# A ring of 34 half blocks, a reordered last attention turn and drain, earlier rounding of weights, and two transpose banks in a fused attention and mixture-of-experts kernel

## The chip, the cores and the metric

The kernel runs on one core of a Trainium2 chip. The metric is the device time of one execution in microseconds (us).

## What is computed

The input `x` has 32 × 256 tokens of width 128, all in float32. The reference, cut to what matters:

```python
# 16 heads of 8; the feature map has no softmax over the sequence
q_prime = exp(q/sqrt(8) @ R - 0.5*|q/sqrt(8)|^2)          # k_prime likewise
kv  = einsum('bhnd,bhne->bhde', k_prime, v)
out = einsum('bhnd,bhde,bhn->bhne', q_prime, kv, 1/(sum(q_prime) + 1e-8))
x = layernorm(x + out @ Wo.T + bo)
# mixture of 8 experts, inner width 256, the two best of each token
probs = softmax(x @ router_w.T); weights, indices = top_k(probs, 2)
weights = weights / (weights.sum(-1) + 1e-6)
h = silu(gate) * up                                       # gate, up = split(x @ w13[e])
x = layernorm(x + sum over the two experts of weight * (h @ w2[e]))
```

## The kernel before, in words

The sums over tokens run over one batch row of 256 tokens. The kernel has three stages.

**Attention turns.** The 8192 tokens are 16 groups of 512 (`GT` = 4 tiles of 128). Turn `i` of every engine's program works on group `i + 1` (transposes of x), `i` (projections, features), `i - 1` (keys and values, attention), `i - 2` (output projection, residual, router, places) and `i - 3` (layer norm, weights of the two experts, scatter): `stage_a_turns`, line 468, runs turns 0 to 15. In each turn ScalarE also copies one half of one expert's `w13` into a rounded `w13_hi` (`round_weights`, L656), and VectorE subtracts it to get `w13_lo` (L1057); products with these weights and with x are made of three matmuls on rounded parts. Each token gets a row number in two tables in DRAM: `lower_rows`, sorted by the lower of its two experts, and `upper_rows`, by the higher. GpSimd writes its normalised row with four numbers of payload into `lower_rows` by an indirect DMA, four a group (`scatter`, L605); it needs the slot (`pick_slots`), the payload (`payload`, L925) and ScalarE's row (`rows_out`, L668).

**Lower visit.** The rows are taken in 44 blocks: 26 pairs of 256 rows (`PAIRS`) and 18 singles of 128, 70 half blocks in all (`SUBS`). Which expert a block belongs to is in a table made on VectorE. The first 16 blocks (`EARLY`) take only rows of the first 11 groups, whose table is made in turn 13 (`early_step`); all others need all groups' rows and the late table (`late_step`, 18 steps, two to a block). SyncE loads a block into the ring `blk_in`, 14 places of a half block each (`load_block`, L499): half block `s` lies in place `s % 14`, and its load waits until GpSimd has stored half block `s - 14`. TensorE transposes it into bank `X_BANK` (`xT_blk`, L1430), ScalarE rounds that (`round_x`, L661), VectorE takes the low part (`xT_copy`, L857), TensorE makes gate and up (`up`, 12 matmuls L1446 for a pair, 3 for a single L1453), ScalarE applies silu (L749), VectorE multiplies (`gate_up`, L1244, L1246), TensorE applies `w2` (`down`, L1608, 8 matmuls for a pair) into bank `Y_BANK`, and VectorE weighs and adds (`weigh_lower`, L1254). For each pair ScalarE first copies the expert's weights into fixed places, `now_hi` and `now_lo` (`weights_in`, L764 and L765). GpSimd stores each half block into `upper_rows` with the row numbers of the second expert (`store_lower`, L625).

**Upper visit.** The same over `upper_rows`; then the second layer norm (VectorE, `inverse_std`, with its steps spread over the blocks), ScalarE's `finish_sub` (L815) and GpSimd's indirect store of each half block to `out` (L644).

**Order around the change.** Every engine's order is written out by hand. After turn 15 each has a drain in which the attention work left over from groups 13 to 15 alternates with the first blocks of the lower visit. TensorE: transposes of block 0, `keys_back(15)`, `output_rows(14)`, block 1's transposes, `key_values(15)`, `up` of block 0, and so on. VectorE: `variance(13)`, `xT_copy(0, 0)`, `residual(14)` ...; the payloads of groups 14 and 15 come behind `lower_step(5)`. GpSimd: the scatter of group 13, stores of half blocks 0 to 3 and 4 to 9 with two `inverse_std` between, the scatters of groups 14 and 15, then stores 10 to 69. SyncE: loads of blocks 0 to 15 with 14 fill DMAs among the last seven, then a wait for all scatters and the late table, then the blocks from 16 on. `LEAD` = 2: TensorE transposes block `j + 2` behind `up` of block `j`.

The upper visit's first six loads wait for all half blocks that their rows can come from (`stores_need`), the next for all 70 stores.

## Time and profile before

| | us |
|---|---|
| median of 3 runs | 427.98 (426.56 to 429.19) |
| the profiled execution, its own time | 428.47 |
| its span, first to last instruction | 426.7 |
| TensorE, VectorE, ScalarE, GpSimd busy in the span | 370.5, 323.4, 306.3, 231.6 |
| mean granted clock of TensorE, share of full speed | 0.965 |

In a row of the chain of waits the columns are start, duration, and what ran; in a timeline row they are start, duration, engine, line, operation, output <- inputs, shape, count, and in square brackets the idle time of the engine before it and what ended it. PE is TensorE's matmuls, PEld its weight loads, DVE VectorE, ACT ScalarE, POOL GpSimd, SPq SyncE's queue. The names in rows are the program's with numbers left out; views of the norm's buffers over `w13_s` show as `w_s`, and the weights in `now_hi` and `now_lo` as `xT_hi` and `xT_lo`, in whose place they lie.

### The profile page before, as it was taken

Reading aid. Unit: us, or ns where it says so; the run is one execution under the profiler, and the core shown is the slowest. Engines: PE = TensorE matmul, PEld = TensorE weight load, DVE = VectorE, ACT = ScalarE, POOL = GpSimd, SP = SyncE. Lnnn points to the kernel's source line nnn. Section 1 sums busy time; section 2 is a strip of 40 time slices with the busy share of each in tenths; the row PEclk is TensorE's granted clock in tenths of the full one; section 3 lists DMA queues with packets and bytes.
Section 4 is the critical chain, followed back from the end, with each engine's and each line's share of the span. In section 5 each row is a group of like instructions: output and inputs, shape, how many; then the busy total and the mean of one; then the engine's idle time right before and its main releaser. Section 6 shows DMA issues by size and latency. Waiting matters only on the chain.

```text
span 426.7 us, 9720 instructions
## 1 busy us (share of the span) xinstructions
PE 370.5 (87%) x2624; PEld 321.5 (75%) x2624; DVE 323.4 (76%) x1647; ACT 306.3 (72%) x682; POOL 231.6 (54%) x251
## 2 busy tenths in 40 slices
PE   3899999999999999778666999999799999999940
PEld 2678888887788877677666999877689999977730
DVE  3547999999999999877562865655489998998980
ACT  3477888887888878776753787465488999977740
POOL 5000555555555545556476676755503757777772
PEclk9999999999999999998896999999999999999975
DMA  7296411111111114003536456552734545553110
GB/s 291 85 320 216 116 52 57 53 50 52 51 52 51 51 51 115 28 27 102 151 99 185 135 138 171 155 139 80 203 97 127 150 137 152 150 152 101 38 49 2
DMA packets 39971, 47.26 MB, mean 111 GB/s; under 512 B 5667, under 2 KB 35238, under 8 KB 39664
## 3 DMA queue, kind: packets, MB, share of 16 engines
q1 hardware_dynamic: 32272, 28.80, 25.1%
q0 software_dynamic: 7648, 17.85, 11.9%
q8 instruction: 23, 0.38, 0.4%
q14 instruction: 28, 0.23, 0.2%
HBM read 26.18 MB, written 20.84 MB: 110 GB/s over the span
## 4 chain that ended last, share of the span: by engine, by line
PE 44%; DVE 30%; POOL 9%; ACT 7%; issue 6%; DMA 1%; POOLq 0%; ACTq 0%; DVEq 0%; SPq 0%
PE bank L1608 13%; PE bank L1446 12%; PE bank L1453 5%; POOL rstd L598 4%; PE bank L1430 3%; DVE stats L867 3%; POOL lower_rows L605 3%; DVE attn L965 3%; PE bank L1412 2%; PE bank L1593 2%; PE bank L1562 2%; DVE idx L939 2%; DVE zrec L962 2%; DVE k_sq_lo L1034 2%; ACT attnT L684 2%
## 5 line engine op out<-in xcount | busy, mean ns | idle before, releaser
L605 POOL DMA_INDIRECT lower_rows<-rows_now x64 | 68.5, 1071 | 59.5 <-ACT rows_now L668 44.2
L644 POOL DMA_INDIRECT out<-w_s,to_token x70 | 68.5, 979 | 44.3 <-ACT w_s L815 17.1
L625 POOL DMA_INDIRECT upper_rows<-blk_in x70 | 67.3, 961 | 37.7 <-DVE blk_in L1254 27.9
L749 ACT ACTIVATE silu_g<-bank 128x512 f32<-128x512 f32 (+1 forms) x88 | 44.5, 505 | 32.7 <-PE bank L1453 18.9
L1446 PE MATMUL bank<-blk_xT_hi,xT_hi 128*128 128x256 f32 x208 | 64.3, 309 | 0.0
L1608 PE MATMUL bank<-w_s,hidden 128*128 x416 | 59.9, 289 | 3.4 <-DVE w_s L1320 1.3
L1446 PE MATMUL bank<-blk_xT_hi,xT_lo 128*128 128x256 f32 x208 | 59.6, 286 | 0.0
L1446 PE MATMUL bank<-blk_xT_lo,xT_hi 128*128 128x256 f32 x208 | 59.5, 286 | 0.0
L1608 PEld LDWEIGHTS bank<-w_s,hidden 128*128 128x128 f32 x416 | 52.6, 199 | 8.6 <-issue 8.0
L1244 DVE TENSOR_TENSOR hidden<-silu_g,bank 128x512 f32<-128x512 f32 x52 | 35.7, 686 | 26.7 <-PE bank L1446 16.2
L661 ACT ACTIVATE blk_xT_hi<-bank 128x256 fp32r<-128x256 f32 (+1 forms) x88 | 29.5, 336 | 23.7 <-PE bank L1430 23.3
L598 POOL TENSOR_TENSOR rstd<-var_eps,minus_half 128x4 f32<-128x4 f32 x16 | 21.4, 1338 | 45.7 <-DVE var_eps L875 45.7
L1430 PE MATMUL bank<-ident,blk_in 128*128 128x128 f32 x140 | 30.3, 277 | 17.0 <-DVE blk_xT_lo L857 9.6
L1446 PEld LDWEIGHTS bank<-blk_xT_hi,xT_hi 128*128 128x128 f32 x208 | 40.8, 196 | 0.2 <-issue 0.2
L1446 PEld LDWEIGHTS bank<-blk_xT_lo,xT_hi 128*128 128x128 f32 x208 | 40.8, 196 | 0.0
L1446 PEld LDWEIGHTS bank<-blk_xT_hi,xT_lo 128*128 128x128 f32 x208 | 40.4, 194 | 0.0
L857 DVE TENSOR_TENSOR blk_xT_lo<-bank,blk_xT_hi 128x256 fp32r<-128x256 f32 (+1 forms) x88 | 31.5, 358 | 8.7 <-ACT blk_xT_hi L661 8.7
L815 ACT ACTIVATE w_s<-w_s 128x128 f32<-128x128 f32 x70 | 30.2, 486 | 6.3 <-DVE w_s L1373 6.3
L1430 PEld LDWEIGHTS bank<-ident,blk_in 128*128 128x128 f32 x140 | 17.5, 141 | 22.2 <-issue 13.4
L764 ACT ACTIVATE xT_hi<-w_hi 128x512 fp32r x52 | 32.8, 630 | 1.9 <-issue 0.9
L765 ACT ACTIVATE xT_lo<-w_lo 128x512 fp32r x52 | 32.1, 618 | 0.0
L1412 PE MATMUL bank<-xT_hi,proj_hi 128*128 128x512 f32 x64 | 29.9, 467 | 0.0
(270 smaller groups left out, 997.1 us busy)
## 6 DMA issues: line engine op xcount, KB each, us to landing
blk_in<-upper_rows SPq DMA_DIRECT2D x26, 260.0 KB, 3.2
x_in<-in_x SPq DMA_DIRECT2D x16, 256.0 KB
x_all<-in_x SPq DMA_DIRECT2D x16, 256.0 KB, 5.9
blk_in<-lower_rows SPq DMA_DIRECT2D x26, 132.0 KB, 2.7
blk_in<-upper_rows SPq DMA_DIRECT2D x18, 130.0 KB, 2.3
w_s<-in_w SPq DMA_DIRECT2D x1, 2048.0 KB, 9.6
upper_rows<-fill_upper SPq DMA_DIRECT2D x13, 130.0 KB, 4.3
blk_in<-lower_rows SPq DMA_DIRECT2D x18, 66.0 KB, 2.5
```

The costliest lines, as they stand in the source:

```text
L598: nc.gpsimd.tensor_tensor(rstd[:, :], var_eps[:, :], minus_half[:, :], ALU.pow).then_inc(pl_rstd, 1)
L605: pool.indirect_dma_start(out=lower_rows[:, :], out_offset=bass.IndirectOffsetOnAxis(ap=rows_now[:, d % 2, t, SLOT_NOW:SLOT_NOW + 1].bitca ...
L625: pool.indirect_dma_start(out=upper_rows[:, :], out_offset=bass.IndirectOffsetOnAxis(ap=blk_in[:, s % RING, SLOT:SLOT + 1].bitcast(U32), a ...
L644: pool.indirect_dma_start(out=out_rows_v[:, :], out_offset=bass.IndirectOffsetOnAxis(ap=to_token[:, s:s + 1], axis=0), in_=out_rows[:, s % ...
L749: nc.scalar.activation(silu_g[:, p, 0:wide], B[GATE_BANKS[p]][:, 0:wide], ACT.Silu).then_inc(d_silu, 1)
L764: nc.scalar.activation(now_hi[:, j % 2, :], w13_hi[:, bass.ds(e, 1), :].rearrange("p a i -> p (a i)"), ACT.Copy)
L765: nc.scalar.activation(now_lo[:, j % 2, :], w13_lo[:, bass.ds(e, 1), :].rearrange("p a i -> p (a i)"), ACT.Copy).then_inc(ac_w, 1)
L1244: nc.vector.tensor_tensor(hidden[:, p, :], silu_g[:, p, :], B[UP_BANKS[p]][:, :], ALU.mult).then_inc(d_mul, 1)
L1412: mm = nc.tensor.matmul(B[bank][:, :], weights[:, which, :], moving[:, par, :], start=(p == 0), stop=(stop and p == 2))
L1430: mm = nc.tensor.transpose(B[X_BANK][:, h * P:(h + 1) * P], blk_in[:, u + h, 0:DIM], ident[:, :])
L1446: mm = nc.tensor.matmul(B[bank][:, c * PAIR:(c + 1) * PAIR], weights[:, p, cols], rows[:, p, :], start=(n == 0), stop=(n == 2))
L1608: mm = nc.tensor.matmul(B[Y_BANK][:, h * P:(h + 1) * P], lhsT, w2_s[:, bass.ds(e, 1), c, :].rearrange("p a d -> p (a d)"), start=(c == 0), ...
```

## The change

- `RING` becomes 34. Places 0 to 13 are `blk_in` as before; places 14 to 33 (`blk_more`) lie in `x_all`, the attention's copy of x, over the tiles of groups 0 to 10. The first load therefore waits for `dv_res >= 11`. The semaphores of loads and stores are one for two places (`LANES` = 17). Half block `s` of visit `v` lies at `(70 v + s) % 34`. The sums of the upper visit keep their own ring of 14 (`SUMS`).
- The 14 fills are issued behind the 16 early loads.
- The weights are rounded by two tables of how many halves a turn takes: ScalarE 4, 4, 5, 1, 1, 1 in turns 0 to 5, VectorE 4, 4, 2 and then 1 a turn in turns 3 to 8.
- Turn 15 is written out (`last_turn`) on TensorE, ScalarE and VectorE, and the drain is written in another order.
- GpSimd does the `inverse_std` of groups 12 and 13 ahead of their scatters, and stores half blocks 4 to 13, four more, before the scatters of groups 14 and 15.
- Transposes use banks 0 and 5 in turn from block 7 on, `down` banks 6 and 7 from block 9 on; TensorE then waits for the copy, or the weighing, of the block before the last.
- `late_step` 0 and 1 move from `lower_step(5)` to `lower_step(6)`, and the rest with them; the payload of group 14 comes behind `lower_step(7)`, that of group 15 behind `lower_step(8)`.
- `weights_in` from block 2 on waits for `d_h` of the block before the last.

The core of the diff:

```diff
-RING = 14
+RING = 34
+RING_A = 14
+SUMS = 14
-X_BANK, Y_BANK = 0, 6
+X_BANKS, Y_BANKS = (0, 5), (6, 7)
+TWO_X, TWO_Y = 7, 9
+HI_HALVES = ((2, 2), (3, 1), (4, 1), (0, 1), (0, 1), (0, 1))
+LO_HALVES = ((2, 2), (3, 1), (1, 1)) + ((0, 1),) * 6
...
+def slot(v, s):
+    return (v * SUBS + s) % RING
...
+        over_x_all = x_all[:, :, :].rearrange("p t d -> p (t d)")
+        blk_more = over_x_all[:, 0:(RING - RING_A) * ROW2].rearrange("p (u r) -> p u r", r=ROW2)
...
-            straight(0, GROUPS)
+            straight(0, GROUPS - 1)
...
# SyncE
                 if v == 0 and s >= RING:
-                    for h in range(n):
-                        sp.wait_ge(blk_stored[u + h], 16 * (s // RING))
+                    sp.wait_ge(blk_stored[u // 2], 2 * 16 * (s // RING))
                 if v == 1 and s < RING:
-                    for h in range(n):
-                        sp.wait_ge(blk_stored[u + h], 16 * (SUBS // RING))
+                    sp.wait_ge(blk_stored[u // 2], 16 * stores_of(u // 2))
...
+            sp.wait_ge(dv_res, EARLY_GROUPS)
             load_blocks(0, 0, 9)
+            load_blocks(0, 9, EARLY)
+            sp.wait_ge(fill_ready, 1)
...
# GpSimd
+            inverse_std(GROUPS - 4)
             inverse_std(GROUPS - 3)
+            scatter(GROUPS - 4)
             scatter(GROUPS - 3)
             inverse_std(GROUPS - 2)
             store_lower(0, 4)
             inverse_std(GROUPS - 1)
-            store_lower(4, 10)
+            store_lower(4, 14)
             scatter(GROUPS - 2)
             scatter(GROUPS - 1)
-            store_lower(10, SUBS)
+            store_lower(14, SUBS)
...
# ScalarE, last_turn
+                keys_out(b)
+                query_squares(a)
+                key_squares(a)
+                act.wait_ge(pe_fk, a)
+                act.wait_ge(w13_l, 2 * EXPERTS)
+                act.wait_ge(table_ready, 1)
+                weights_in(0, 0)
+                exp_gaps(d)
+                rows_out(d)
+                values_out(a, par)
+                query_features(a)
+                key_features(a)
...
# ScalarE, drain
             round_x(0, 0)
             keys_out(GROUPS - 1)
+            attention_out(GROUPS - 2)
             act.wait_ge(pe_fk, GROUPS)
-            weights_in(0, 0)
+            weights_in(0, 1)
+            exp_gaps(GROUPS - 3)
             round_x(0, 1)
-            exp_gaps(GROUPS - 3)
-            weights_in(0, 1)
+            rows_out(GROUPS - 3)
             silu(0, 0)
-            rows_out(GROUPS - 3)
             round_x(0, 2)
             weights_in(0, 2)
-            step(0, 1)
+            silu(0, 1)
+            weights_in(0, 3)
+            silu(0, 2)
+            round_x(0, 3)
             attention_out(GROUPS - 1)
-            step(0, 2)
+            round_x(0, 4)
+            weights_in(0, 4)
+            step(0, 3)
             act.wait_ge(dv_norm, GROUPS - 1)
             rows_out(GROUPS - 2)
-            step(0, 3)
             step(0, 4)
+            step(0, 5)
             act.wait_ge(dv_norm, GROUPS)
             rows_out(GROUPS - 1)
+            step(0, 6)
             nc.scalar.activation(exp_late[:, :, :, :], gap_late[:, :, :, :], ACT.Exp).then_inc(ac_exp8, 1)
...
# VectorE, last_turn and the new drain
+                variance(d)
+                low_queries(a)
+                residual(c)
+                shift_and_gaps(d, gap8_norm[:, :, :])
+                mask_kv(b)
+                variance(c)
+                low_keys(a)
+                dve.wait_ge(ac_exp8, d + 1)
+                weights_of(d, exp8[:, :, :])
+                payload(d)
+                attend(b)
+                xT_copy(0, 0)
+                largest(c)
+                choose(c)
...
             shift_and_gaps(d - 2, gap8_norm[:, :, :])
+            take_places(c - 2)
             xT_copy(0, 1)
+            pick_slots(c - 2)
+            mask_kv(c)
...
+            lower_step(6, True)
+            lower_step(7, True)
             dve.wait_ge(ac_exp8, GROUPS - 1)
+            late_weights(d - 1)
+            lower_step(8, True)
+            late_weights(d)
+            for j in range(9, BLOCKS + LEAD):
                 lower_step(j, True)
...
# TensorE, drain
             up(0, 0, experts[0, 0])
+            xT_blk(0, 1)
+            places(GROUPS - 3)
+            key_values(GROUPS - 1, (GROUPS - 1) % 2)
+            output_rows(GROUPS - 2)
+            pe.wait_ge(dv_kv, GROUPS)
+            up(0, 1, experts[0, 1])
             xT_blk(0, 2)
             expert_of(0, 2)
+            attention(GROUPS - 1, last_att_halves)
+            pe.wait_ge(w2_in, 16)
+            down(0, 0, experts.pop((0, 0)))
+            up(0, 2, experts[0, 2])
             xT_blk(0, 3)
             expert_of(0, 3)
+            attention_back(GROUPS - 1, 5)
+            down(0, 1, experts.pop((0, 1)))
+            up(0, 3, experts[0, 3])
+            xT_blk(0, 4)
+            expert_of(0, 4)
             places(GROUPS - 2)
+            down(0, 2, experts.pop((0, 2)))
             output_rows(GROUPS - 1)
+            xT_blk(0, 5)
+            expert_of(0, 5)
+            step(0, 4)
+            step(0, 5)
             places(GROUPS - 1)
+            for j in range(6, BLOCKS):
                 step(0, j)
```

## Rows read from the trace of the kernel before

**Rows 1.** Busy time by stretch: stretch, its length, busy (count) of each engine, clock, DMA share, GB/s.
```profile
core 0: us, PE busy (x) PEld busy (x) DVE busy (x) ACT busy (x) POOL busy (x), PEclk, DMA share, GB/s
20.00:181.00 161.00, 151.60 (x1063) 126.72 (x1062) 140.57 (x795) 129.66 (x271) 76.31 (x66) 1.00 0.28 87
176.00:210.40 34.40, 25.57 (x195) 23.79 (x194) 24.80 (x143) 26.51 (x52) 17.54 (x18) 0.93 0.22 67
...
228.00:232.80 4.80, 4.63 (x22) 4.37 (x21) 1.39 (x5) 2.13 (x4) 3.51 (x5) 0.50 0.68 187
235.00:268.00 33.00, 32.08 (x270) 31.01 (x269) 22.25 (x65) 26.06 (x49) 23.70 (x25) 1.00 0.55 150
...
322.00:370.00 48.00, 47.07 (x396) 45.60 (x395) 43.49 (x235) 45.31 (x102) 29.03 (x30) 1.00 0.51 141
```

**Rows 2.** The chain of waits through one attention turn, 90 to 101 us.
```profile
90.23 0.77 DVE attn L965 x2
...
100.45 0.42 DVE attn L965
```

**Rows 3.** The chain of waits in the lower visit's pairs.
```profile
264.12 1.42 PE bank L1446 x12
265.55 0.22 PE bank L1430 x2
265.76 0.89 PE bank L1608 x8
266.66 1.45 PE bank L1446 x12
```

**Rows 4.** Timeline of TensorE from block 0 to block 12.
```profile
179.24 0.35 PE L1446 MATMUL bank<-blk_xT_hi,xT_hi 128*128 128x256 f32 x1
...
207.89 0.41 PE L1430 MATMUL bank<-ident,blk_in 128*128 128x128 f32 x2 [3.13 <-DVE blk_xT_lo L857]
...
227.58 0.69 PE L1430 MATMUL bank<-ident,blk_in 128*128 128x128 f32 x2 [6.87 <-DMA blk_in<-lower_rows]
...
233.86 0.36 PE L1446 MATMUL bank<-blk_xT_hi,xT_hi 128*128 128x256 f32 x1
```

**Rows 5.** Timeline of GpSimd: first and last of the eight scatters.
```profile
210.88 0.96 POOL L605 DMA_INDIRECT lower_rows<-rows_now  x1 [0.30 <-issue]
...
219.72 0.96 POOL L605 DMA_INDIRECT lower_rows<-rows_now  x1 [0.30 <-issue]
```

**Rows 6.** The chain of waits from the store to block 12's load.
```profile
222.25 2.61 DMA upper_rows<-blk_in
...
225.06 2.48 DMA blk_in<-lower_rows
```

**Rows 7.** Timeline of TensorE and VectorE in the same turn.
```profile
91.04 0.66 PE L1562 MATMUL bank<-ident,attn 128*128 128x128 f32 x4 [0.47 <-DVE attn L965]
...
92.67 0.43 DVE L1057 TENSOR_TENSOR w_lo<-w_s,w_hi 128x256 fp32r<-128x256 f32 x1 [0.35 <-ACT w_hi L656]
...
94.48 0.68 DVE L1002 TENSOR_TENSOR q_sq_lo<-q_sq,q_sq_hi 128x512 fp32r<-128x512 f32 x1
95.08 0.75 DVE L886 TENSOR_TENSOR resid<-bank,x_all 128x256 f32<-128x256 f32 x2
```

**Rows 8.** Waits over the whole span: total us, times, longest; both lie in the first turns.
```profile
ACT v_ext L708 <- PE bank L1529: 6.4, 3, 2.5
...
DVE den L958 <- PE bank L1540: 2.1, 2, 1.7
```

**Rows 9.** DMA issues: KB, us from issue to landing; the one of `w13`.
```profile
w_s<-in_w SPq DMA_DIRECT2D x1, 2048.0 KB, 9.6
```

**Rows 10.** Timelines of VectorE and ScalarE before the last scatters.
```profile
203.07 1.28 ACT L799 ACT_TABLE_LOAD   x1
204.36 0.26 ACT L799 ACTIVATE exp_late<-gap_late 128x64 f32<-128x64 f32 x1
...
206.56 0.69 DVE L1244 TENSOR_TENSOR hidden<-silu_g,bank 128x512 f32<-128x512 f32 x1 [4.65 <-ACT silu_g L749]
...
210.27 0.16 DVE L926 TENSOR_TENSOR rows_now<-share,w_first 128x4 f32<-128x4 f32 x1
```

**Rows 11.** Timeline of TensorE where the upper visit begins.
```profile
306.85 0.41 PE L1430 MATMUL bank<-ident,blk_in 128*128 128x128 f32 x2 [1.02 <-DVE blk_xT_lo L857]
```

**Rows 12.** Timeline of GpSimd: 17th and 70th of the stores to `out`.
```profile
349.05 0.98 POOL L644 DMA_INDIRECT out<-w_s,to_token  x1 [3.28 <-ACT w_s L815]
...
418.65 0.98 POOL L644 DMA_INDIRECT out<-w_s,to_token  x1 [0.30 <-issue]
```

481 lines of the change are left out of this document (263 added, 218 removed).

## Prediction

> **What bounds the kernel now.** I read the busy times by stretch first, then the chain of waits, then the engines' timelines around the places where the chain leaves TensorE. The kernel has three stages. In the attention turns (to 181 us) TensorE and VectorE are both near full, 151.6 and 140.6 of 161 us [rows 1], and one turn takes 10.22 us, from the start of `attn` at 90.23 to the next at 100.45 [rows 2]. In the lower visit's pairs TensorE alone is full, 32.1 of 33 us [rows 1]: 12 matmuls, 8 matmuls and 2 transposes, 1.42 + 0.89 + 0.22 = 2.53 us for a pair [rows 3]. In the upper visit TensorE is full again, with ScalarE and VectorE close behind it [rows 1].
> Between the first two stages TensorE waits. Block 0's matmuls start at 179.24, block 12's only at 233.86; twelve pairs at 2.53 need 30.4 us, and I estimate 6 more for the attention work left over, so about 18 of the 54.6 us are waits or a slow clock [rows 4]. The largest waits are 3.13 us before the transposes of block 8, for VectorE's copy, and 6.87 us before those of block 12, for a load [rows 4]. Block 12 sits in half blocks 24 and 25, which in a ring of 14 are the places of 10 and 11. GpSimd stores those two only after the eight scatters of groups 14 and 15, which run at 1.265 us each from 210.88 to 220.68 [rows 5]. From the start of that store to TensorE's transposes it is 222.25 to 227.58, 5.33 us: 2.61 for the store to land, 2.48 for the load and 0.24 between [rows 6].
>
> **Weights rounded early.** In a late turn VectorE waits 0.35 us for `w_hi` and spends 92.67 to 93.10 on `w_lo` [rows 7]. From turn 9 on both go: the statistics could start 0.78 us earlier. They don't bring all of it, because two other things are then late. The low part of `q_sq`, at 94.48 now, needs ScalarE's rounding, which gains only the 0.4 us of the `w_hi` copy; and the residual at 95.08 [rows 7] needs the output matmuls, which end shortly before it and depend on `attn`, not on `w_lo`. TensorE idles 0.47 us a turn before the transposes of `attn` [rows 7], and that is the ceiling. I take 0.35 to 0.4 for the seven ends of turns 9 to 15, 0.3 for turns 6 to 8 (only the waiting and ScalarE's copy go) and 0.1 for turns 3 to 5: 2.6 + 0.9 + 0.3, about 4 us (bounds 0 and 13 × 0.47 = 6). The copies added to turns 0 to 2 are 10 on ScalarE and 7 on VectorE, each about 0.4 us. Nine of the ten stand just before `v_ext`, where ScalarE idles 6.4 us in the first three turns, at most 2.5 at once; VectorE idles 1.7 us before the first `den` [rows 8]. I charge nothing; without that cover they'd cost 3 us. The weights' load is issued at 2.3 us and lands 9.6 later [rows 9], before ScalarE's new wait at 16.
>
> **The drain.** So the last turn begins 4 us earlier. In it `variance(13)` and the first block's copy go ahead of `largest` and `choose`, the first expert's weights are copied before the exponentials, and `up(0, 0)` follows at about 171 instead of 179.2. From there I laid each engine's new order out by hand with the durations of the trace (VectorE: residual 1.0, variance 1.5, choosing 1.5, weights and payload 1.1, attend 1.65, a block's three operations 1.5; ScalarE: 1.9 a block, 1.55 a group's rows). VectorE comes out so: `attend(14)` ends at 170.1, `choose(13)` 171.9, block 1's copy 174.0, `mask_kv(15)` 174.9, payload 13 176.0, residual 14 177.0, block 0's product 177.7, `attend(15)` 179.7, product 1 180.4, `choose(14)` 182.4, product 2 183.4, variance 14 186.8, product 3 187.4, residual 15 189.8, product 4 192.9 (it waits for ScalarE's rows of group 14), variance 15 195.3, product 5 195.9, `choose(15)` 197.8, product 6 201.4, product 7 206.2 (table loads). `up` of block 1 comes at 175 (181.8 before), block 4 at 187 (197.5), block 6 at 198 (203.1). The lead shrinks, since VectorE and ScalarE must still do all leftovers of groups 13 to 15; VectorE is busy 24.8 us of 34.4 between 176 and 210.4 [rows 1].
> The point that matters is when the scatters of groups 14 and 15 can run. Payload 15 was ready at 210.43 [rows 10]. It now stands behind three more block steps (1.5 us plus two table steps of some 0.3 to 0.8): 3 × 2.2 to 2.5, about 7 us later, less the 4 us of the turns, less part of the 9.6 us in which VectorE had no work there; I get 211.6, and payload 14 at 208.4. GpSimd has four more stores before the scatters, 4 × 1.265 = 5.1 us, of which the last wait for block 6; they end at about 210. So the eight scatters run from about 210 to 220, where they ran before. Bounds: 206 (all idle time recovered) and 216 (none, and one more step like that of block 5, whose product VectorE awaited 4.6 us [rows 10]).
> ScalarE's two table loads around `exp_late` are 1.28 us each, and the next activation follows at once, 204.36 behind 203.07 + 1.28 [rows 10]. They stand between blocks 6 and 7 now, as they stood between 4 and 5. The Trainium skill, "ScalarE: Activation LUTs", section "What ACT_TABLE_LOAD costs", puts a drain of about 1.38 us beside each load; by that the pair would cost 5.3 instead of 2.6 us and payload 14 would be some 2.7 us later. The rows show no such gap here, and the sum goes by the rows.
>
> **Ring of 34.** The first 16 pairs now load while attention runs. What block 12 was before, the first block behind the scatters, is now block 16, because its rows need all groups. It doesn't wait for a store, but the scatter takes the store's place: last scatter begun at 219 to 220, plus 5.33 us, 224.5 to 225.5 at TensorE. TensorE wants it at 221 to 223 and still waits 2 to 4 us. So at the same instant, 225.5 against 227.58, it is four pairs further: 4 × 2.53 + 2.1 = **12.2 us**. With the bounds of the scatters, 206 and 216, this is 10.1 + 2.1 + 4 = 16 (then TensorE's own work limits it) and 6.2.
> Behind that the wider ring costs nothing: block 17 + k waits for stores 2k and 2k + 1, done 10 us or more before. The 14 fills are issued in one run (about 0.5 us each, 7 us) behind the early loads; only loads that wait for the scatters are queued behind them. The added wait for `dv_res` is met in turn 12, a turn before the table; those for `dv_logit` and `dv_place` are met 3 us and more before. `up` of block 1 now waits for `mask_kv(15)` on VectorE; that is in the 175 above, and behind it on TensorE stand the last attention and `down` of block 0. No row shows 16 loads in flight at once; the stretch they fall in has a DMA share of 0.28 [rows 1], so I take 0, between 0 and the 2 us by which an upper load lands later than a short one, and no block is waiting for them.
>
> **Two transpose banks, two output banks.** From block 12's matmuls to block 24's, 233.86 to 266.66, twelve steps take 32.8 us instead of 30.4 [rows 3, 4]; part is waiting for the weighing of the block before. I take **1.0** of the 2.4. At the boundary of the visits TensorE idles 1.02 us before the second transposes of the upper visit, for VectorE's copy of the first [rows 11]: **0.8**. In the upper visit's pairs 396 matmuls, 18 pairs of 22, fill 48 us: 2.67 a pair against 2.53. ScalarE is busy 45.3 of the 48 [rows 1], so at most 0.14 a pair, 26 × 0.14 = 3.6 us, could go. But GpSimd issues its last 54 row stores from 349.05 to 418.65 at 1.283 us, 68.0 of 69.6 us [rows 12]: later than that only 1.6 us is free. I take **0.6**. All three lie between 0 and the 2.4, 1.0 and 3.6 us named; below 0 I see nothing, since the banks add no instruction.
>
> **Sum.** 12.2 + 1.0 + 0.8 + 0.6 = 14.6 us; the 4 us of the turns are inside the 12.2, being spent in the drain. The profiled execution took 428.47 us (span 426.7 and 1.8 around it), which gives 413.9; the median of the runs shown is 0.5 below it, so **413.4 us**.
>
> **Rivals.**
> A: the scatters slip. `payload(14)` and `(15)` stand behind `lower_step(7)` and `(8)`, and each of these waits for `silu`, which waits for TensorE. For it: one such wait was 4.6 us [rows 10]. Against: that was the table loads, counted once. If it recurs twice the scatters end at 227 and the gain falls by 6.3: **420 us**.
> B: GpSimd takes over. After the scatters it has 56 stores, 70.8 us, ending at 291 if back to back; TensorE's last block of the visit ends at about 291 too. The upper visit's seventh block needs all of them, 2.6 us for landing and about 3.7 for its load, and has 3 to 4 us of room. If each store were issued 0.1 us slower, all of that room and 2 us more would go: **416 us**. Nothing in the rows, 1.265 throughout, speaks for it.
> C, the slower side: TensorE's clock. After the wait of 6.87 us the granted clock is 0.50 for 4.8 us, the lower level, 1.2 GHz, and in them TensorE gets through 22 matmuls, one pair, instead of two [rows 1]. The new drain has gaps of 1 to 3 us at nearly each of blocks 1 to 8. If the clock stayed at the lower level there, TensorE would bound it: ten blocks × 2.3 = 23 us of cost against 14.6 of gain, **436 us**. It decides from seven blocks on. The Trainium skill, "TensorE: Matmul & The Clock Gate", section "HAM oscillation — how this bites in real kernels", tells of a kernel in which every burst behind a wait starts at the lower level. Against it: over the whole drain before, 176 to 210.4, with its gap of 3.13 us, the mean clock is 0.93 [rows 1].
> D: the change does little: the early loads are there but something in front of them, as the 4 us of turns lost to TensorE and the scatters 7 us late, leaves a gain under 4 us: **425 us**.
>
> **Chances.** Forecast 0.74, A 0.12, B 0.04, C 0.05, D 0.05. A measurement here tells about 1% (4.3 us) from no change: faster by more 0.89, within 0.06, slower 0.05. The forecast's own range by its bounds is 409 to 418; with A's end and B, leaving out C and D, 408.5 to 420.
>
> **What would show it.** Right: turns 9 to 14 at 9.8 to 9.9 us; `up` of block 0 near 171; no TensorE wait for a load before block 16, and that one at 224 to 227; scatters of 14 and 15 ending at 219 to 223; first upper block at 292 to 295; stores to `out` dense to the end. Wrong: turns still at 10.2; a load wait before block 16; payload 15 behind 216; clock rows at 0.5 for more than 10 us of the drain; GpSimd the releaser of the upper visit's first loads.

## The result, and the profile after

The kernel after takes 407.56 us (median of 4 runs, 405.79 to 409.88) against 427.27 for the kernel before (426.06 to 429.19): ratio 0.954, 95% interval 0.947 to 0.960. It is faster, by 19.7 us where 14.6 were forecast; 407.56 lies 0.9 us below the forecast's lower end of 408.5. The profiled execution has a span of 406.8 us. The page:

```profile
span 406.8 us, 9678 instructions
## 1 busy us (share of the span) xinstructions
PE 359.0 (88%) x2624; PEld 319.1 (78%) x2624; DVE 320.0 (79%) x1647; ACT 304.3 (75%) x682; POOL 226.5 (56%) x251
```

TensorE, VectorE and ScalarE execute as many instructions as before (2624, 1647 and 682). Of the 19.9 us by which the span is shorter, 8.4 were idle time of TensorE; the other 11.5 are busy time, 370.5 to 359.0. The records of neighbouring matmuls overlap, so matmuls that start further apart, or run at the lower clock, also cover more time: in the 17 steps between the lower visit's singles, 170 matmuls cover 27.72 us before and 24.82 after. Stretches of the kernel after, with the columns of [rows 1]:

```profile
176.00:210.40 34.40, 28.31 (x215) 26.57 (x215) 24.45 (x126) 25.39 (x49) 18.82 (x20) 0.90 0.27 84
198.00:204.00 6.00, 5.50 (x30) 5.50 (x31) 3.23 (x17) 3.99 (x9) 4.48 (x6) 0.50 0.26 94
...
224.60:232.00 7.40, 5.51 (x33) 4.98 (x32) 4.10 (x17) 3.09 (x7) 5.57 (x7) 0.77 0.84 231
235.00:255.00 20.00, 20.00 (x176) 20.00 (x175) 12.98 (x32) 17.08 (x32) 15.12 (x17) 1.00 0.62 169
303.00:351.00 48.00, 48.00 (x419) 48.00 (x418) 45.33 (x245) 46.70 (x108) 30.32 (x31) 1.00 0.59 180
```

The lower pairs and the upper ones now fill TensorE to the last tenth of a microsecond: 419 matmuls in 48 us where [rows 1] has 396. In the drain it is busy 28.3 of 34.4 us instead of 25.6. The chain of waits through a turn, answering to [rows 2, 7], and the next turn's `attn` on VectorE's timeline:

```profile
89.72 0.77 DVE attn L1053 x2
...
90.53 0.65 PE bank L1685 x4
91.19 0.53 PE bank L1634 x4
```

```profile
99.59 0.75 DVE L1053 TENSOR_TENSOR attn<-bank,zrec 128x256 f32<-128x256 f32 x2
```

A turn takes 99.59 − 89.72 = 9.87 us, and TensorE starts on `attn` at once: the 0.47 us of idle time of [rows 7] are gone. TensorE's timeline at the marks of [rows 4], and behind them the first and last single of the lower visit (L1586), the first block of the upper visit and the transposes of its seventh:

```profile
172.05 0.36 PE L1579 MATMUL bank<-blk_xT_hi,xT_hi 128*128 128x256 f32 x1 [0.27 <-issue]
...
198.50 0.23 PE L1614 MATMUL bank<-chosen,before 128*128 128x64 bf16 x1 [2.62 <-DVE chosen L1036]
...
227.70 0.53 PE L1563 MATMUL bank<-ident,x_all 128*128 128x128 f32 x2 [1.83 <-DMA x_all<-lower_rows]
...
233.14 0.36 PE L1579 MATMUL bank<-blk_xT_hi,xT_hi 128*128 128x256 f32 x1
...
258.25 0.48 PE L1586 MATMUL bank<-w_hi,blk_xT_hi 128*128 x1
...
283.07 0.48 PE L1586 MATMUL bank<-w_hi,blk_xT_hi 128*128 x1
...
288.08 0.38 PE L1579 MATMUL bank<-blk_xT_hi,xT_hi 128*128 128x256 f32 x1 [0.18 <-DVE blk_xT_lo L945]
...
300.25 0.44 PE L1563 MATMUL bank<-ident,x_all 128*128 128x128 f32 x2 [1.25 <-DMA x_all<-upper_rows]
```

233.14 is block 16, whose transposes at 227.70 are the first for which TensorE waits for a load; its matmuls start 0.7 us ahead of the instant at which block 12's did before (233.86). In the kernel before the same marks are 179.24 for block 0, 307.02 for the upper visit's first block, and for block 16 and the first and last single:

```profile
244.98 0.36 PE L1446 MATMUL bank<-blk_xT_hi,xT_hi 128*128 128x256 f32 x1
...
271.29 0.48 PE L1453 MATMUL bank<-w_hi,blk_xT_hi 128*128 x1
...
300.81 0.48 PE L1453 MATMUL bank<-w_hi,blk_xT_hi 128*128 x1
```

The chain of waits from the last scatter to block 16, answering to [rows 5, 6]:

```profile
220.33 3.21 DMA lower_rows<-rows_now
...
223.69 1.16 SPq L529
...
225.01 2.64 DMA x_all<-lower_rows
...
227.70 0.53 PE bank L1563 x2
```

And from the last of the lower stores to the upper visit's seventh block:

```profile
291.14 4.58 DMA upper_rows<-blk_in
...
295.74 1.47 SPq L529
...
297.39 2.82 DMA x_all<-upper_rows
...
300.25 0.44 PE bank L1563 x2
```

L529 is the read of row numbers into registers of the queue's engine, ten of them in the first chain, seven in the second. GpSimd's timeline at the end, answering to [rows 12], has its 54 last stores back to back, each 1.283 us behind the one before; the last record of the waits is the DMA queue's engine waiting for TensorE at the end of the program:

```profile
329.21 0.98 POOL L689 DMA_INDIRECT out<-w_s,to_token  x1 [2.65 <-ACT w_s L902]
...
397.20 0.98 POOL L689 DMA_INDIRECT out<-w_s,to_token  x1 [0.31 <-issue]
```

```profile
SPq L157 <- PEq L157: 7.2, 1, 7.2
```

With these marks the difference divides as follows. Each entry is by how much the stretch became shorter than in the profiled execution before; "again" is a second profiled execution of the kernel after (its run is below). The kernel before was profiled once.

| stretch | after | again | forecast |
|---|---|---|---|
| to block 16 of the lower visit | 11.8 | 14.5 | 12.2 |
| blocks 16 to 25 | 1.2 | 1.2 | 1.0 |
| the 17 steps between lower singles | 4.7 | 4.7 | none |
| last single to the first upper block | 1.2 | 1.35 | 0.8 |
| from there to the 17th row stored to `out` | 0.9 | −2.3 | 0.6 |
| 17th to last store | 1.6 | 1.6 | in the 0.6 |
| last store to the end of the span | −1.55 | −1.55 | none |
| sum | 19.9 | 19.5 | 14.6 |

The forecast's 1.0 was for blocks 12 to 24. Two executions of one kernel differ by 2.7 us at block 16 and by 3.2 us from there to the 17th row, so these two entries are good to about 3 us; the others agree within 0.2. The largest entry that the forecast lacks is that of the singles: 29.52 us for 17 steps before, 24.82 after, 1.74 and 1.46 a step.

### The profile page after: what moved, and what is told of

It is laid out like the page before. It is cut to its first block, busy times and chain, and to the rows that moved or that the text cites. A ratio compares the mean times of both kernels' runs of the same rounds, so it can differ in the third digit from the quotient of the medians.

```text
span 406.8 us, 9678 instructions
## 1 busy us (share of the span) xinstructions
PE 359.0 (88%) x2624; PEld 319.1 (78%) x2624; DVE 320.0 (79%) x1647; ACT 304.3 (75%) x682; POOL 226.5 (56%) x251
## 4 chain that ended last, share of the span: by engine, by line
PE 32%; DVE 31%; ACT 14%; issue 7%; DMA 6%; POOL 5%; SPq 3%; POOLq 0%; ACTq 0%; DVEq 0%
PE bank L1579 9%; PE bank L1778 7%; PE bank L1542 3%; PE bank L1586 3%; DMA x_in<-in_x 2%; DVE attn L1053 2%; DVE idx L1027 2%; DVE resid L974 2%; ACT w_s L902 2%; PE bank L1563 2%; PE bank L1685 2%; SPq L494 2%; ACT q_sq L735 2%; DVE zrec L1050 2%; DVE k_sq_lo L1089 2%
## 5 line engine op out<-in xcount | busy, mean ns | idle before, releaser
L845 ACT ACTIVATE silu_g<-bank 128x512 f32<-128x512 f32 (+1 forms) x88 | 44.6, 507 | 21.2 <-PE bank L1586 14.5
L1778 PE MATMUL bank<-w_s,hidden 128*128 x416 | 57.8, 283 | 2.6 <-DVE blk_in L1370 1.2
L641 POOL TENSOR_TENSOR rstd<-var_eps,minus_half 128x4 f32<-128x4 f32 x16 | 17.0, 1064 | 51.4 <-DVE var_eps L963 47.5
L668 POOL DMA_INDIRECT upper_rows<-x_all x40 | 38.4, 960 | 12.2 <-issue 9.1
L668 POOL DMA_INDIRECT upper_rows<-blk_in x30 | 29.0, 965 | 10.3 <-issue 6.0
L714 ACT ACTIVATE rows_now<-resid,shift,rstd 128x128 f32<-128x128 f32 x64 | 26.2, 479 | 4.1 <-DVE gap_late L987 4.1
```

The costliest lines, as they stand in the source:

```text
L668: pool.indirect_dma_start(out=upper_rows[:, :], out_offset=bass.IndirectOffsetOnAxis(ap=row_at(slot(0, s), SLOT, SLOT + 1).bitcast(U32), a ...
L845: nc.scalar.activation(silu_g[:, p, 0:wide], B[GATE_BANKS[p]][:, 0:wide], ACT.Silu).then_inc(d_silu, 1)
L1778: mm = nc.tensor.matmul(B[y_bank(J)][:, h * P:(h + 1) * P], lhsT, w2_s[:, bass.ds(e, 1), c, :].rearrange("p a d -> p (a d)"), start=(c == ...
```

## The experiments

Each kernel was timed beside the kernel before. "Steps" are 17 single steps of the lower visit; "16", "upper" and "row 17" are the starts of block 16's matmuls, of the upper visit's first and of the 17th store to `out` in the profiled execution. In `norm4` and `best` the 17th row lies within a burst of stores, and the gap comes at the 29th.

| run | median us | ratio (95%) | 16 | steps | upper | row 17 | span |
|---|---|---|---|---|---|---|---|
| before | 426.3 to 428.1 | 1 | 244.98 | 29.52 | 307.02 | 349.05 | 426.7 |
| after | 407.56 | 0.954 (0.947–0.960) | 233.14 | 24.82 | 288.08 | 329.21 | 406.8 |
| after_again | 406.84 | 0.952 (0.948–0.956) | 230.45 | 24.84 | 285.25 | 329.59 | 407.2 |
| one_x | 412.07 | 0.967 (0.964–0.971) | 230.07 | 28.78 | 289.06 | 330.61 | 409.1 |
| one_y | 411.81 | 0.966 (0.962–0.969) | 232.01 | 26.02 | 288.78 | 330.74 | 409.6 |
| one_xy | 415.19 | 0.974 (0.970–0.978) | 230.18 | 29.70 | 291.06 | 334.06 | 412.9 |
| before_banks | 417.51 | 0.979 (0.976–0.982) | 242.62 | 25.00 | 299.68 | 339.60 | 415.7 |
| one_x_number_first | 409.25 | 0.959 (0.956–0.962) | 232.74 | 26.07 | 289.04 | 329.56 | 407.6 |
| ring14 | 424.04 | 0.994 (0.991–0.996) | 249.77 | 24.96 | 306.86 | 346.77 | 422.7 |
| ring14_fills | 415.73 | 0.975 (0.971–0.978) | 239.59 | 24.95 | 297.64 | 337.57 | 413.5 |
| old_weights | 410.97 | 0.964 (0.961–0.968) | 236.11 | 24.92 | 290.99 | 330.93 | 408.5 |
| drain_alone | 430.05 | 1.006 (1.003–1.008) | 243.82 | 29.70 | 307.28 | 349.22 | 426.8 |
| scatter_first | 409.85 | 0.961 (0.958–0.965) | 228.98 | 24.92 | 287.58 | 330.24 | 407.8 |
| ring24 | 405.58 | 0.951 (0.948–0.954) | 230.22 | 24.80 | 285.03 | 326.33 | 403.1 |
| numbers_first | 404.87 | 0.950 (0.947–0.952) | 230.51 | 24.90 | 285.56 | 325.52 | 403.1 |
| norm4 | 406.92 | 0.953 (0.951–0.955) | 231.47 | 24.81 | 286.51 | 325.39 | 405.2 |
| best | 404.38 | 0.948 (0.946–0.949) | 228.69 | 24.83 | 284.36 | 323.38 | 403.2 |
| ring24_numbers | 404.10 | 0.947 (0.944–0.951) | 228.95 | 24.91 | 285.20 | 325.21 | 402.0 |

**One X bank.**

```diff
-TWO_X, TWO_Y = 7, 9
+TWO_X, TWO_Y = 999, 9
```

> The kernel after, with a single bank for the transposed rows (X) in the whole kernel; the two output banks (Y) stay. Theory: the step from one single to the next in the lower visit fell from 1.73 to 1.475 us because the transposes of the next block no longer wait for the low part of the block before in the one X bank. Then it is back at 1.7 or more here, 17 steps cost about 4.4 us, the boundary of the visits costs 1.0 more, and the load wait of 1.2 us at the upper visit's seventh block goes: 411 to 412.5 us against 407.6. Rival 1, the Y bank did it: single step 1.48, time within 1 us of after. Rival 2, the wide ring did it (loads no longer wait for stores): the same as rival 1. Rival 3, GpSimd hides it: singles at 1.73, but its row stores run back to back to 292 us anyway, and the time grows by under 2 us.

Measured: 412.07 us, 17 steps in 28.78 us, 4.0 more than with two banks. The step and the time came as the theory has them. The boundary did not grow (5.09 us against 5.01), and the wait at the seventh upper block shrank but did not go (that step and the next are 3.43 and 3.00 us instead of 4.39 and 2.54). All three rivals fall: the step is 1.69 us, and the time grew by 4.5.

**One Y bank.**

```diff
-TWO_X, TWO_Y = 7, 9
+TWO_X, TWO_Y = 7, 999
```

> The kernel after, with a single output bank (Y); the two X banks stay. Theory: the singles keep 1.48 us a step, the pairs of the lower visit lose at most 0.1 each (1 us), the upper visit's pairs as much: 408 to 410 us. Rival 1, the Y bank made the singles faster: 1.7 us a step, 411 to 412.5 us. Rival 2, the wide ring did it: within 0.5 us of after.

Measured: 411.81 us, above the range. The singles take 26.02, so 1.2 us of theirs are the Y bank's. The lower pairs lose nothing (25.11 us from block 16 to the first single, exactly as with two banks). The boundary costs 0.6 more, and the 54 last rows, which two banks let GpSimd store back to back, have gaps again: 69.2 us instead of 68.0. The time is rival 1's, its step is not: 1.53 us, where it has 1.7. I had sized the Y bank at 1 to 2; it is 4 to 5.

**One of each, all the rest of the change.**

```diff
-TWO_X, TWO_Y = 7, 9
+TWO_X, TWO_Y = 999, 999
```

> The kernel after, with one X bank and one Y bank, all else as it stands: ring, drain and weights alone. Theory: this is what the forecast's terms outside the banks make: 12.2 us of the ring and the drain; single step 1.73 or more, time 412 to 414 us. Rival (the wide ring made the singles faster): single step 1.48, time 408 to 410 us.

Measured: 415.19 us, ratio 0.974, a little above the range. The rest of the change thus gains 11.0 us (1 − 0.9743, times 427), and the banks on top of it 8.8 (0.9743 − 0.9538; give or take 3 us, by the two intervals). With single banks block 16 to the first single is 25.11 us as well, so what I had put down to the banks between blocks 12 and 24 was never theirs. It is the ring's: this stretch takes 25.1 to 25.2 us in every run with a ring of 24 or 34, with one bank or two, and 26.3 to 28.3 in every run with 14.

**The banks alone, in the kernel before.**

```diff
-X_BANK, Y_BANK = 0, 6
+X_BANKS, Y_BANKS = (0, 5), (6, 7)
+TWO_X, TWO_Y = 17, 17
...
                 if J > 0:
-                    pe.wait_ge(d_xTc, J)
+                    pe.wait_ge(d_xTc, J if J <= TWO_X else J - 1)
```

(and the same for the output banks, as in the kernel after.)

> The kernel before with two X and two Y banks from block 17 on, nothing else changed. Theory: the singles' step falls to 1.48 us here too, 4.4 us in the lower visit; 0.8 to 1.2 at the boundary and 1 in the pairs of both visits: 420 to 422 us against 427.3. Rival 1, the ring of 14 holds the singles back (a load that waits for a store): single step stays at 1.7, time 425 to 427 us. Rival 2, GpSimd's stores take over: single step 1.48, but a load wait of 2 us or more in the upper visit's first blocks: 423 to 425 us.

Measured: 417.51 us, ratio 0.979: 9.0 us by the banks alone (7.6 to 10.4), more than the theory's 5 to 7, and the same as they are worth on top of the rest. By the profiled executions it is 4.5 us in the 17 steps (25.00 us, with the ring of 14 too), 1.4 at the boundary (4.83), 2.1 from there to the 17th row, 1.6 from the 17th row to the last, and 0.9 lost ahead of the first single, 8.7 in all. The spans differ by 2.4 us more, but ahead of block 16, where this kernel still has one bank: that is the spread between executions. Both rivals fall.

**Why a bank costs 0.23 us a single.** In the kernel with one X bank TensorE's timeline shows the transposes of the next block (L1563), the transposes of `hidden` (L1760) behind them, and between them, unseen, the read of an expert's number:

```profile
262.61 0.27 PE L1563 MATMUL bank<-ident,x_all 128*128 128x128 f32 x1
263.01 0.41 PE L1760 MATMUL bank<-ident,hidden 128*128 128x128 f32 x2
...
264.51 0.27 PE L1563 MATMUL bank<-ident,x_all 128*128 128x128 f32 x1
264.62 0.38 PE L1760 MATMUL bank<-ident,hidden 128*128 128x128 f32 x2
...
265.99 0.27 PE L1563 MATMUL bank<-ident,x_all 128*128 128x128 f32 x1
266.38 0.41 PE L1760 MATMUL bank<-ident,hidden 128*128 128x128 f32 x2
```

Every other time 0.39 to 0.54 us lie between the two instead of 0.11. This edit reads the number before the transposes that may wait:

```diff
                 if j + LEAD < BLOCKS:
+                    expert_of(v, j + LEAD)
                     xT_blk(v, j + LEAD)
-                    expert_of(v, j + LEAD)
```

> The kernel with one X bank of the run before, and TensorE reads the expert number of block j + 2 ahead of that block's transposes, no longer behind them. In the kernel with one X bank a single takes 1.69 us (28.78 us for 17) against 1.46 with two (24.82). Theory: half of the 0.23 us is the wait for the bank itself, half is that the number's read stands behind the waiting transposes in TensorE's queue and then holds back the next instruction (the trace calls such idle time issue). Then 17 singles take 26.5 to 27.5 us here, and the time falls by 1.5 to 2.5 us against the one-bank kernel's 412.1. Rival: the wait for the bank is all of it; 28.5 to 29 us for 17 singles, the same time within 1 us.

Measured: 409.25 us, 17 steps in 26.07, a little better than the theory's range. It gives back 2.7 of the 4.0 us that the second bank saves, and the spacing is 0.10 to 0.14 throughout:

```profile
263.22 0.27 PE L1563 MATMUL bank<-ident,x_all 128*128 128x128 f32 x1
263.33 0.38 PE L1760 MATMUL bank<-ident,hidden 128*128 128x128 f32 x2
...
264.70 0.27 PE L1563 MATMUL bank<-ident,x_all 128*128 128x128 f32 x1
264.81 0.38 PE L1760 MATMUL bank<-ident,hidden 128*128 128x128 f32 x2
```

So two thirds of what the X bank cost the singles was the number's read standing behind the wait; the wait itself is the smaller part. The rival falls.

**The ring of 14 in the kernel after.**

```diff
-RING = 34
+RING = 14
...
-            if u < RING_A:
+            if u < RING_A or RING == RING_A:
```

(The constants of the stores needed are set for 14.)

> The kernel after with a ring of 14 half blocks in place of 34; drain, order of stores, weights and banks stay. Theory: blocks 12 and 13 need the stores of half blocks 10 to 13, which GpSimd now issues ahead of the scatters, so they come without a long wait; blocks 14 and 15 need half blocks 14 to 17, stored behind the scatters. So the first block behind the scatters is 14, two pairs earlier than in the kernel after: its transposes at 227 to 229, block 16's matmuls at 236 to 239 (after: 233.1, with one X bank 230.1). The loss of 5 to 6.5 us is smaller at the end, since 1.9 us of load waiting at the upper visit's seventh block goes: 410.5 to 413 us. Rival 1, the reordered stores did it all and the 20 more half blocks nothing: within 1 us of after. Rival 2, the ring did it all: block 12 waits to 225 or later, loss 10 us or more, 417 us or more.

Measured: 424.04 us. Block 14's transposes came at 227.25, as expected, but block 16's at 244.16, behind a wait of 9.67 us that I had not foreseen. The time is rival 2's, but not its cause, since block 12 did not wait to 225. The chain of waits:

```profile
224.72 3.13 DMA upper_rows<-blk_in
228.00 0.37 SPq L544
...
229.41 0.38 SPq L514
...
235.12 0.33 SPq L512
```

L544 is the load of block 15, L514 and L512 the fills, which the change had moved behind it. The next run puts them back:

```diff
-            load_blocks(0, 9, EARLY)
-            sp.wait_ge(fill_ready, 1)
...
+            for j in range(9, EARLY):
+                load_block(0, j, rows[j - 9])
...
+                if 9 <= j < 12:
+                    for e in range(1, EXPERTS)[3 * (j - 9):3 * (j - 8)]:
+                        fill(0, starts[e], e)
...
```

> The kernel with the ring of 14 of the run before, and the fourteen fills back where the kernel before had them: between the loads of blocks 9 to 14, no longer behind that of block 15. In the run before, block 14's transposes came at 227.25, as expected, but block 16's only at 244.16, and the trace shows the fills at 229 to 238 and block 16's load at 242. Theory: the fills stood in the queue behind loads that waited for stores, and the loads behind the scatters wait for the fills; with the fills in front, block 16's matmuls come at 237 to 240 instead of 249.8, and the time is 411 to 414 us instead of 424.0. Rival: the ring itself costs this much (block 16 waits for the stores of half blocks 18 and 19 whatever the fills do); block 16 at 245 or later, 419 us or more.

Measured: 415.73 us, 8.3 less, with block 16 at 239.59: the theory for the place of the loss is right, the time 1.7 above its range, since the blocks behind 16 keep waiting for stores (28.3 us to the first single instead of 25.1). The wider ring is worth 8.9 us (0.9747 − 0.9538; give or take 3 us). Fills behind the early loads cost 8.3 us with the ring of 14; with 34 the chain above leads from the last scatter to block 16 and shows no fill.

**The weights as before.**

```diff
-HI_HALVES = ((2, 2), (3, 1), (4, 1), (0, 1), (0, 1), (0, 1))
-LO_HALVES = ((2, 2), (3, 1), (1, 1)) + ((0, 1),) * 6
+HI_HALVES = ((0, 1),) * 14 + ((0, 2),)
+LO_HALVES = ((0, 1),) * 14 + ((0, 2),)
```

> The kernel after with the weights rounded as before, one half in each of the turns 0 to 14, and the sixteenth half in turn 14 too. Theory: turns 0 to 2 get 0.6 us back, late turns take 10.2 us again instead of 9.87, the first up comes 2.5 to 3.5 us later (174.5 to 175.5), and so do the scatters and all behind them: 409.5 to 411 us. Rival, the turns' gain is lost in the drain, where the leftovers of the attention bind: block 16 at the same instant, 407 to 408.5 us.

Measured: 410.97 us. A late turn takes 10.20 us (`attn` at 89.55 and 99.75), block 0 starts at 175.09, 4.1 later than in the second profile after (171.01), and block 16 at 236.11, 5.7 later. Early rounding is worth 4.4 us (0.9642 − 0.9538; give or take 3 us).

**The reordered drain alone.** Ring of 14, fills between the loads as in `ring14_fills`, one bank each, weights as before (against the kernel after):

```diff
-RING = 34
+RING = 14
...
-TWO_X, TWO_Y = 7, 9
-HI_HALVES = ((2, 2), (3, 1), (4, 1), (0, 1), (0, 1), (0, 1))
-LO_HALVES = ((2, 2), (3, 1), (1, 1)) + ((0, 1),) * 6
+TWO_X, TWO_Y = 999, 999
+HI_HALVES = ((0, 1),) * 14 + ((0, 2),)
+LO_HALVES = ((0, 1),) * 14 + ((0, 2),)
...
```

> The kernel before with the reordered last turn, drain and stores alone: a ring of 14, fills among the early loads, one X and one Y bank, the weights rounded one half a turn. By the runs so far, as shares of before: 0.975 for the ring of 14 with all else, 0.0205 for the banks, 0.0104 for the weights, which together make 1.005. Theory: the order of the drain is worth nothing by itself and only pays with the ring: 424 to 429 us. Rival: it moves block 12 ahead of the scatters by itself and gains 3 us or more, 423.5 or less.

Measured: 430.05 us, ratio 1.006 (1.003 to 1.008), just above the range and slightly slower than before. The first block that a load holds up is now 14, not 12, but its transposes come at 231.73, since the scatters start at 215.04 instead of 210.88. Block 16 is 1.2 us earlier, and the singles start at 271.31 against 271.29. The order of the drain gains nothing without the ring. What it gains with the ring no run shows, since none has the wide ring and the old order.

**Scatters earlier, stores later.**

```diff
-            store_lower(4, 14)
+            store_lower(4, 10)
             scatter(GROUPS - 2)
             scatter(GROUPS - 1)
-            store_lower(14, SUBS)
+            store_lower(10, SUBS)
```

> The kernel after with the last eight scatters placed after store 9, as in the kernel before, and stores 10 to 13 behind them. Theory: GpSimd then stands idle until payload 14 is there (209.9), so the scatters come only 1.5 us earlier (they end near 219.8), and four stores more are left behind them, which puts the end of the lower stores from 292 to 295 or 296. Block 16 comes up to 1.5 us earlier, the load wait at the upper visit's seventh block grows from 1.9 to 5 us: 409 to 411 us. Rival, the scatters are what binds and the stores are not: block 16 earlier by 3 to 5 us and the time down by 2 us or more, 405.5 us or less.

Measured: 409.85 us. Block 16 comes 1.5 us earlier than in the second profile after, the last lower store at 293.84 instead of 290.30; from the last single to the first upper block it is 8.6 us instead of 4.9, with waits of 3.52 and 0.65 us for the first upper loads. The time is the theory's, and the four stores left behind the scatters cost more than the earlier block 16 gains. But the loss stands before the first upper block and not, as the theory has it, at the seventh, whose step is 4.63.

**The kernel after once more, and a ring of 24.** The first is the unchanged kernel after; the second:

```diff
-RING = 34
+RING = 24
...
```

> The kernel after, unchanged, as the reference for the other three on the same chip: ratio to before 0.950 to 0.958, 406 to 408.5 us; block 16's matmuls between 230 and 233.2 us; 9.6 us from the last store to the end of the span.

> The kernel after with a ring of 24 half blocks. Blocks 12 to 15 then wait for the stores of half blocks 0 to 7, which GpSimd issues at 188 to 201 us, long before TensorE wants them at 219; and 24 semaphores instead of 34 count loads and stores. Theory: the ring of 34 is wider than needed, so block 16 comes at the same time as in the kernel after, and the 1.6 us by which the end of the span lies later behind the last store goes with the semaphores: 7.9 to 8.1 us there, 405 to 406.5 us in all. Rival 1: the end stays at 9.6 and the time within 0.5 us of after's. Rival 2: blocks 12 to 15 or the fills behind them come late: block 16 behind 235, 410 us or more.

Measured: 406.84 us for the kernel after and 405.58 for the ring of 24; their intervals overlap. Block 16 comes at 230.45 and 230.22. So 24 half blocks do what 34 do, and rival 2 falls. From the last store to the end of the span it is 8.8 us with 24, 9.6 with 34, 7.9 with 14, but 8.05 in the kernel before, which has 28 semaphores for loads and stores, more than the 24 here. A count of semaphores doesn't explain that; the theory half falls, and the cause of these 0.8 to 1.6 us stays open.

**Towards a faster version.** First, row numbers read before the waits that the two chains above show:

```diff
-            for n in scattered:
-                sp.wait_ge(n, 16 * TILES // 2)
             sp.wait_ge(table_ready, 2)
-            load_blocks(0, EARLY, PAIRS)
+            rows = row_numbers(0, EARLY, PAIRS - EARLY)
+            for n in scattered:
+                sp.wait_ge(n, 16 * TILES // 2)
+            for j in range(EARLY, PAIRS):
+                load_block(0, j, rows[j - EARLY])
...
+            rows = row_numbers(1, AHEAD, 13 - AHEAD)
             for lane in range(LANES):
                 sp.wait_ge(blk_stored[lane], 16 * stores_of(lane))
...
+            for j in range(AHEAD, 13):
+                load_block(1, j, rows[j - AHEAD])
...
```

> The kernel after, where the DMA queue's engine reads the row numbers of blocks 16 to 25 before it waits for the last scatters, and those of the upper visit's blocks 6 to 12 before it waits for the last lower stores. In the kernel after, it is 7.37 us from the last scatter's start (220.33) to block 16's transposes (227.70), and 9.1 from the last store's start (291.14) to those of the upper visit's seventh block (300.25), where a store or a scatter lands in 2.6 and a load takes 2.5 to 3. Theory: 1.5 to 2 us of each is the reading of 10 and of 7 numbers; block 16's transposes come 5.3 to 6 us behind the last scatter, the upper wait (step 4.39 instead of 2.53) shrinks to under 3.2, and the time is 1.5 to 2 us less than after's: 405 to 406.5 us. Rival: the loads stand in a full queue of transfers (the DMA share is 0.75 to 1.0 there), and the distances stay within 0.5 us.

Measured: 404.87 us. From the last store to the seventh upper block's transposes it is 290.68 to 296.46, 5.8 us instead of 9.1; from the last scatter to block 16's 6.5 instead of 7.4, less than expected. The upper step is 3.17. The reads are 1.16 and 1.47 us in the chains above; the first load behind the last store is issued 2.87 us after that store's start instead of 6.25, so the store landed sooner as well in this execution, which the edit does not explain.

Then smaller groups of norms, and all of it together with the expert's number read first:

```diff
-NORM_SIZES = (2, 2) + (4,) * 3 + (6,) * 6 + (4, 4, 3, 3, 2, 2)
+NORM_SIZES = (2, 2) + (4,) * 6 + (6,) * 4 + (4, 4, 3, 3, 2, 2)
```

> The kernel after, where the norms' groups of rows are (2, 2) + 6 of 4 + 4 of 6 + the rest, in place of (2, 2) + 3 of 4 + 6 of 6: the rows from the 17th on come in smaller groups. Theory: the end of the kernel is GpSimd's 54 last stores, back to back from the 17th row (329.21) to 397.20, and not TensorE, which ends 15 us earlier. The 17th row needs one block less, 2.5 us earlier, of which 2.35 count (the burst before ends at 326.9): 404.5 to 406 us. Rival: the norms' arithmetic or TensorE sets the end: the time stays within 0.5 us or grows, as there are more small operations on VectorE.

> The kernel after with the row numbers read ahead of both waits, the smaller groups of rows and TensorE's expert number read ahead of the transposes in every step. Theory: the first two add up, since the waits move the 17th row earlier by another 1.85 us and the burst in front of it with it: 402 to 404 us; the last edit adds nothing, as with two X banks a single takes 1.46 us already. Rival: the last rows' own arithmetic sets the end once GpSimd has 4 us less to do behind it: 404.5 us or more.

> The ring of 24 together with the row numbers read ahead of the two waits. If both hold, their gains add up: 402.5 to 404 us, below the 404.9 of the numbers alone. Rival: the end of the span stays at 9.6 us behind the last store, 404.5 to 405.5 us.

Measured: 406.92 us for the groups alone: the stores from the 5th to the 28th are one burst now, but GpSimd then waits at 339.51 for the next group of 6, and restarts at 342.95; the gap has only moved. All together take 404.38 us, between the theory's 404 and the rival's 404.5 and no better than the row numbers alone, whose interval overlaps. The ring of 24 with the row numbers takes 404.10 us, ratio 0.947. By the medians it and `numbers_first` are 2 to 2.7 us faster than the kernel after, but the intervals of their ratios (0.944 to 0.951 and 0.947 to 0.952) overlap with that kernel's (0.948 to 0.956), so a gain over it is likely and not shown.

## Why the forecast missed

By its own steps:

- **Weights: right in the main.** Turns at 9.87 us (9.8 to 9.9 was named for turns 9 to 14), but from the 12th `attn` to the 14th, where the blocks' table is made, 10.80 and 10.20 (10.99 and 10.58 before). Block 0 starts at 171.01 in the second profile, where the forecast says 171. In the first it is at 172.05, since there a group's load of `x` came late and the third turn took 11.5 us; the copies added to turns 0 to 2 cost next to nothing, as taken: `attn` of that turn is at 48.82 in the second profile and at 48.71 with the weights as before. Leaving the edit out costs 4.4 us, for 4 forecast.
- **Drain: right in its marks, a little off in its end.** The scatters run from 211.41 to 221.3 (forecast 210 to 220), the payloads are written at 209.68 and 212.86 (208.4 and 211.6). Block 6 starts at 198.72 (198). Of the rules of the Trainium skill that the forecast weighed, "ScalarE: Activation LUTs", section "What ACT_TABLE_LOAD costs", would have a drain beside each table load; ScalarE's timeline shows none:

```profile
203.67 1.28 ACT L886 ACT_TABLE_LOAD   x1
204.96 0.26 ACT L886 ACTIVATE exp_late<-gap_late 128x64 f32<-128x64 f32 x1
205.24 1.28 ACT L845 ACT_TABLE_LOAD   x1
206.53 0.60 ACT L845 ACTIVATE silu_g<-bank 128x512 f32<-128x512 f32 x1
```

- **Ring: right, by a compensation.** 12.2 us forecast to block 16, 11.8 and 14.5 in the two profiles; by the medians the change without the banks gains 11.0 (9.3 to 12.7). The last leg was too short: it is 7.37 us from the last scatter to block 16's transposes, not 5.33, because the landing takes 3.21 instead of 2.61 and the queue reads ten row numbers in between, 1.16 us, which the old path from [rows 6] did not have. So they come at 227.70 (226.28 in the second profile), not 224.5 to 225.5. Two errors the other way made up for these 2.2 us. From block 12's matmuls to block 16's it had been 11.12 us and not 4 × 2.53 = 10.12, and from the transposes to the matmuls it is 5.44 us where block 12's took 6.28: 12.2 − 2.2 + 1.0 + 0.8 = 11.8. That was luck. TensorE's clock has a part in it and in the spread: from block 0 to block 16 its mean is 0.90 before, 0.92 in the first profile after and 0.97 in the second, where the transposes-to-matmuls leg takes 4.17 us.
- **Two banks: the step that failed.** It was sized at 1.0 + 0.8 + 0.6 = 2.4 us, and it is 8.8 (9.0 in the kernel before). The 1.0 on the lower pairs is not the banks' but the ring's (with one bank each these pairs are as fast). It was also read a little too high: the 32.8 us end at a row of the chain, 266.66, and on the timeline, where they begin, block 24 starts at 266.41. The 18 singles of the lower visit, of which I had shown no row, were left out altogether: 4.7 us. The boundary's 0.8 is 1.1 to 1.4, and the upper visit's 0.6 is 3.1 to 3.7. TensorE's timeline of the kernel before had the sign: from one single to the next it is 2.28 us and then 1.48, the long step holding a gap.

```profile
284.89 0.48 PE L1453 MATMUL bank<-w_hi,blk_xT_hi 128*128 x1
...
286.48 0.41 PE L1593 MATMUL bank<-ident,hidden 128*128 128x128 f32 x2 [0.38 <-issue]
...
287.17 0.48 PE L1453 MATMUL bank<-w_hi,blk_xT_hi 128*128 x1
...
288.65 0.48 PE L1453 MATMUL bank<-w_hi,blk_xT_hi 128*128 x1
```

  The cap on the upper visit's gain ("later than that only 1.6 us is free") took the start of the 54 stores as fixed, when it moves with TensorE: alone in the kernel before, the banks bring the 17th row 2.1 us closer to the visit's start. This missing gain, and not the parts in front of it, is why 407.56 us came out below the range.
- **Rivals.** A did not come. B came in part, against my 0.04: GpSimd stores back to back to 292, and since the lower visit ends at about 287 and not at 291, the room of 3 to 4 us is gone; the seventh upper block waits for the last store. That costs 1.9 us in the first profile and about 4.7 in the second (steps of 6.03 and 3.71 instead of 2.53), and it is why the second profile's lead of 2.7 us at block 16 has vanished by its 17th row, 329.59 against 329.21. C did not come: the clock is 0.90 over 176 to 210.4, against 0.93 before, and at 0.50 for one stretch of it, 198 to 204, behind the wait of 2.62 us. Behind the wait of 1.83 us for block 16 it is at 0.50 again, 228 to 231, which the second profile, with 1.75 us of idle time at the same place, does not have. The Trainium skill, "TensorE: Matmul & The Clock Gate", section "HAM oscillation — how this bites in real kernels", tells of a kernel in which every burst behind a wait starts at the lower level. Here two did in one execution and one in the other, not each of ten blocks. D did not come. Of the named marks three were missed: the first upper block (292 to 295 named, 288.08 found), block 16's transposes (224 to 227 named, 227.70 found, though 226.28 in the second profile), and the turns with the table. Of the signs of being wrong one came in part: GpSimd's last store is what the upper visit's seventh load waits for.

The parts outside the banks add up: ring 8.9 (when it alone is missing), weights 4.4 (likewise) and drain −2.4 (when alone) make 10.9, against the 11.0 measured together. Each is good to about 3 us, so this shows no overlap and doesn't rule a small one out. Left open: the 1.55 us by which the span's end lies later behind the last store, and what the order of the drain is worth with the wide ring.

## What to carry to other kernels

A forecast by stages must have a row for every stage: set each stage's step against the engine's own work in it, and price the gap before saying which edit reaches it. A wait at the head of a queue can also cost what is read from memory into registers behind it, here 2.7 us in 17 steps; put such reads ahead of the wait. When one engine is sped up, look for the engine that runs back to back beside it, here GpSimd: its last lower store is what the upper visit then waits for. And try the smaller buffer: 24 half blocks do what 34 do.

## What was unexpected of the hardware

- A register's read of an expert number, hidden when TensorE runs on, shows as some 0.3 to 0.4 us more between the two transposes (0.39 to 0.54 instead of 0.11) when it stands behind a wait that has just ended. Over 17 steps that is 2.7 us, where the wait itself costs 1.3.
- Ten row numbers take the DMA queue's engine 1.16 us in the chain above (0.96 to 1.22 in other runs), seven 1.47 us.
- An indirect store that others load behind took 2.61 us to land before, 3.21 for the last scatter and 4.58 and 4.15 for the last lower store, with 357 and 303 GB/s moving on the mean between 285 and 290 us, just ahead of that last store.
- The same idle time of TensorE need not have the same effect on its clock: behind 1.83 us before block 16 it fell to 0.50 for some 3 us in one execution of the kernel after, and behind 1.75 us at the same place it stayed at 1.00 in the other.
- The end of the program behind the last store is 7.9, 8.8 and 9.6 us with rings of 14, 24 and 34, and 8.05 in the kernel before; the queue's engine waits there for TensorE, 5.5, 6.4, 7.2 and 5.7 us.
